# Bias rows on GpSimd instead of TensorE, and the first images and the last weights moved, in a two-layer vision tower on one core

### What does this kernel compute?

```python
h = tok_ref(x, W, b, class_token, pos_embed)          # 64 x 197 x 192
h = h + attn0(layernorm(h))
h = h + expert_ffn(layernorm(h))                      # top 1 of 3, hidden 768
a = softmax_heads(layernorm(h)) @ w_proj.T + b_proj   # 12 heads
h = h + a
x = layernorm(h)
cls, patch = x[:, :6], x[:, 6:]
patch_out = gelu(patch @ fc1_w.T + fc1_b) @ fc2_w.T + fc2_b
hid_all = gelu(einsum("bnd,ahd->bnah", cls, atom_in_w) + atom_in_b)   # 5 atoms
cand = einsum("bnrh,nrdh->bnrd", hid_all[pairs], atom_out_w[dst]) + atom_out_b[dst]
h = h + concat([chosen(cand) * gate_probability, patch_out])
```

### What was edited?

The two bias rows are loaded as a tile of 99 equal rows (`bias_tile`), and GpSimd adds them to `h` once for each image and layer, at the stages maxT and out1_0; VectorE waits for that before it adds the bank. The first pair's patches and tokens are placed behind the attention weights' transposes, ahead of the wait for the late weights, and its first norms among the transposes. The buffers xin, xg and xT become tiles that the atoms' weights later take over: the five input weights and two of the output weights are loaded behind the last pair's tokens, the other three output weights once the input weights are turned. The atoms' transposes use four banks, evicted by VectorE and ScalarE in turn, and all of them come before the atoms' matmuls. Moved code (the loops over `turns` now stand behind the definitions of the stages) is left out below.

```diff
+FIRST_TOKENS = [("x0", 0, 0), ("x1", 0, 0)] + [(name, p, 0) for name in ("tok0", "tok1") for p in range(2)]
+FIRST_NORMS = [("stat1", 0, 0), ("stat1", 1, 0), ("norm1", 0, 0)]
...
-    return [stage for stage in order if stage[:2] not in (("x0", 1), ("x1", 1))]
+    return [stage for stage in order if stage[:2] not in (("x0", 1), ("x1", 1)) and stage not in FIRST_TOKENS + FIRST_NORMS]
...
-        bias_pair = sb("bias_pair", [128, 2, D], F32R)
+        bias_tile = sb("bias_tile", [R, 2, D])
...
-        atom_in_n = [sb(f"atom_in_n{a}", [128, HC, D]) for a in range(ATOMS)]
-        atom_out_n = [sb(f"atom_out_n{a}", [KC, NK, F]) for a in range(ATOMS)]
+        atom_in_n = [(room(xin_room, a, HC * D) if a < 3 else room(xT, a - 3, HC * D)).rearrange("p (c d) -> p c d", c=HC)
+                     for a in range(ATOMS)]
+        out_rooms = [(xg_room, 0), (xg_room, 1), (xin_room, 0), (xin_room, 1), (xT, 0)]
...
+        early_turns = in_turns + [job for jobs in out_turns[:EARLY_OUT] for job in jobs]
+        late_turns = cls_turns + [job for jobs in out_turns[EARLY_OUT:] for job in jobs]
+        atom_turns = early_turns + late_turns
...
         @block.sync
...
+            def load_atoms():
+                for p in range(2):
+                    sp.wait_ge(tok_done[p], PAIRS)
+                for a in range(ATOMS):
+                    sp.dma_start(atom_in_n[a], atom_in_w[a].rearrange("(p c) d -> p c d", c=HC)).then_inc(ld_atom_in, 16)
+                for a in range(EARLY_OUT):
+                    sp.dma_start(atom_out_n[a], atom_out_w[a].rearrange("(k p) f -> p k f", k=NK)).then_inc(ld_atom_in, 16)
+
+            stages("x0", 0, 0)
+            run_stages(sp, stages, store_w1, load_atoms)
...
+            sp.wait_ge(c_turned, len(in_turns))
+            for a in range(EARLY_OUT, ATOMS):
+                sp.dma_start(atom_out_n[a], atom_out_w[a].rearrange("(k p) f -> p k f", k=NK)).then_inc(ld_atom_out, 16)
...
         @block.gpsimd
...
+                if name in ("maxT", "out1_0"):
+
+                    j = int(name == "out1_0")
+                    pool.wait_ge(xn_ready[p], norm_count(3 + j, it))
+                    pool.wait_ge(xn_tail[p], norm_count(3 + j, it))
+                    if j:
+                        pool.wait_ge(cls_stored[p], 32 * it + 64)
+                    pool.nop(nofuse=True)
+                    g.tensor_tensor(h_tiles[p], h_tiles[p], bias_tile[:, j, :].unsqueeze(1).broadcast_to([R, T, D]),
+                                    ALU.add).then_inc(h_biased[p], 1)
...
+            for stage in FIRST_NORMS:
+                stages(*stage)
+            pool.wait_ge(ld_late, 16 * 12)
             run_stages(pool, stages)
...
         @block.tensor
...
-                    t_.matmul(b[0:R, t * D:(t + 1) * D], hidT[p][:, c, t * R:(t + 1) * R], w[:, c, :],
-                              start=(c == 0), stop=False)
-                last = t_.matmul(b[0:R, t * D:(t + 1) * D], ones_pair[:], pair, start=False, stop=True)
+                    last = t_.matmul(b[0:R, t * D:(t + 1) * D], hidT[p][:, c, t * R:(t + 1) * R], w[:, c, :],
+                                     start=(c == 0), stop=(pair is None and c == HC - 1))
+                if pair is not None:
+                    last = t_.matmul(b[0:R, t * D:(t + 1) * D], ones_pair[:], pair, start=False, stop=True)
...
-                                           for gr in range(GROUPS)] + [(ones_pair[:], bias_pair[:, 0, :])])
+                                           for gr in range(GROUPS)])
...
-                    hid_out(p, it, 1, int(name[5]), fc2_wT, bias_pair[:, 1, :])
+                    hid_out(p, it, 1, int(name[5]), fc2_wT, None)
...
+                if j == ATTN_TURNS:
+                    pe.wait_ge(w_placed, ATTN_TURNS)
+                    for stage in FIRST_TOKENS:
+                        stages(*stage)
+                    pe.wait_ge(ld_late, 16 * 12)
+                if j == 10:
+                    for p in range(2):
+                        pe.wait_ge(tok_ready[p], 1)
...
+            pe.wait_ge(ld_atom_in, 16 * (ATOMS + EARLY_OUT))
+            pe.wait_ge(out_ready[0], PAIRS)
+            for n, (ins, _) in enumerate(atom_turns):
+                if n == len(early_turns):
+                    pe.wait_ge(ld_rows, 16)
+                if n == len(early_turns) + len(cls_turns):
+                    pe.wait_ge(ld_atom_out, 16 * (ATOMS - EARLY_OUT))
+                if n >= 4:
+                    pe.wait_ge(c_placed[n % 2], (n - 4) // 2 + 1)
+                turn(ins, all_banks[n % 4], c_turned)
...
-                    accumulate(dst, [(atom_inT[a % 2][:, k, c, :], clsT_v(k, a)) for k in range(NK)]
+                    dst = all_banks[4 + u % 2][:, 0:w].rearrange("p (n b) -> p n b", b=IMAGES)
+                    accumulate(dst, [(atom_inT[a][:, k, c, :], clsT_v(k, a)) for k in range(NK)]
...
         @block.vector
...
                     dve.wait_ge(proj_done[p], it + 1)
+                    dve.wait_ge(h_biased[p], 2 * it + 1)
                     v.tensor_tensor(h[p], b[0][0:R, 0:T * D], h[p], ALU.add).then_inc(h_ready[p], 1)
                 elif name == "out1_1":
                     dve.wait_ge(y_done[p], 2 * it + 2)
-                    dve.wait_ge(cls_stored[p], 32 * it + 64)
+                    dve.wait_ge(h_biased[p], 2 * it + 2)
...
+                if j == ATTN_TURNS:
+                    dve.wait_ge(pos_ready, 1)
+                    for stage in FIRST_TOKENS:
+                        stages(*stage)
+                if j == ATTN_TURNS + 8:
+                    for stage in FIRST_NORMS:
+                        stages(*stage)
...
+            for n, (ins, dst) in enumerate(atom_turns):
+                if n % 2 == 0:
+                    dve.wait_ge(c_turned, n + 1)
+                    v.tensor_copy(dst, all_banks[n % 4][0:ins[0].shape[1], 0:width(ins)]).then_inc(c_placed[0], 1)
...
         @block.scalar
...
             run_stages(act, stages, split_w1)
+            act.wait_ge(cls_ready, 1)
+            for n, (ins, dst) in enumerate(atom_turns):
+                if n % 2:
+                    act.wait_ge(c_turned, n + 1)
+                    s_.activation(dst, all_banks[n % 4][0:ins[0].shape[1], 0:width(ins)], ACT.Copy).then_inc(c_placed[1], 1)
```

More of the change, by code:

```diff
@@ L42 @@
 NCLS, ATOMS = 6, 5
+EARLY_OUT = 2
 EPS = 1e-5
@@ L146, in vit_kernel @@
         fc2_wT = sb("fc2_wT", [128, HC, D])
+        xin_room = sb("xin_room", [128, PS * SIDE])
+        xg_room = sb("xg_room", [128, GRID * PS * PS])
+        xT = sb("xT", [128, 2 * XROWS * GRID + 4])
+        xin = xin_room[0:XROWS, :].rearrange("p (i w) -> p i w", i=PS)
+        xg = xg_room[0:XROWS, :].rearrange("p (x j) -> p x j", x=GRID)
         q_stack = [sb(f"q_stack{p}", [128, HEADS, SP_], F32R) for p in range(2)]
@@ L233, in vit_kernel, with room @@
             probs = [(probs_first[p], sb(f"probs_rest{p}", [R, RING - 2, T, SP_], stack=loop)) for p in range(2)]
[L235 to L236 removed]
+        def room(tile, j, n):
+            return tile[:, j * n:(j + 1) * n]
+        atom_in_n = [(room(xin_room, a, HC * D) if a < 3 else room(xT, a - 3, HC * D)).rearrange("p (c d) -> p c d", c=HC)
+                     for a in range(ATOMS)]
+        out_rooms = [(xg_room, 0), (xg_room, 1), (xin_room, 0), (xin_room, 1), (xT, 0)]
+        atom_out_n = [room(tile, j, NK * F)[0:KC].rearrange("p (k f) -> p k f", k=NK) for tile, j in out_rooms]
         def ring(p, s):
@@ L251, in vit_kernel @@
         coef = sb("coef", [IMAGES, NCLS, 2])
-        atom_inT = [sb(f"atom_inT{a}", [KC, NK, HC, 128]) for a in range(2)]
+        atom_inT = [sb(f"atom_inT{a}", [KC, NK, HC, 128]) for a in range(ATOMS)]
         atom_outT = [sb(f"atom_outT{a}", [128, HC, D]) for a in range(ATOMS)]
@@ L266, in vit_kernel @@
         ld_rows, ld_atom_bias = sem("ld_rows"), sem("ld_atom_bias")
-        ld_atom = [sem(f"ld_atom_{a}") for a in range(ATOMS)]
-        consts, zeros = sem("consts"), sem("zeros")
+        ld_atom_in, ld_atom_out = sem("ld_atom_in"), sem("ld_atom_out")
+        consts, zeros, pos_ready = sem("consts"), sem("zeros"), sem("pos_ready")
         w_turned, w_high, w_placed = sem("w_turned"), sem("w_high"), sem("w_placed")
@@ L275, in vit_kernel @@
         xn_ready, xn_turned, xnT_ready = both("xn_ready"), both("xn_turned"), both("xnT_ready")
-        xn_tail = both("xn_tail")
+        xn_tail, h_biased = both("xn_tail"), both("h_biased")
         xn_high, g_high = both("xn_high"), both("g_high")
@@ L298, in vit_kernel @@
         cls_stored, stored = both("cls_stored"), both("stored")
-        c_turned, c_placed, a_hid, a_gelu = sem("c_turned"), sem("c_placed"), sem("a_hid"), sem("a_gelu")
+        c_turned, c_placed, a_hid, a_gelu = sem("c_turned"), both("c_placed"), sem("a_hid"), sem("a_gelu")
         cand_done, cls_step, cls_pool, cls_exp = (sem("cand_done"), sem("cls_step"), sem("cls_pool"),
@@ L371, in vit_kernel @@
```

(133 more changed lines are left out.)

42 lines of the change are left out of this document (13 added, 29 removed).

### Where does the old version spend its time?

How to read it: one execution, slowest core, us unless ns; L and a number is a source line. 1 busy time by engine, 2 the same in 40 slices (tenths; PEclk the granted TensorE clock), 3 DMA queues, 4 the chain that set the end, 5 groups by cost and what they waited for, 6 DMA issues and landing times.

```text
span 2956.3 us, 64499 instructions
## 1 busy us (share of the span) xinstructions
PE 2754.3 (93%) x23190; PEld 2556.5 (86%) x23190; DVE 1971.1 (67%) x4840; ACT 1389.7 (47%) x2902; POOL 542.3 (18%) x1002
## 2 busy tenths in 40 slices
PE   5799999999999999999999999999999999999868
PEld 4689888988898889889988998899889988988766
DVE  4466776677667666776776667767766777677534
ACT  1345454545554454445445544554555455544421
POOL 1121122122121211221122112211221122111100
PEclk9789999999999999999999999999999999999978
DMA  4313221322232223222322232222213322221230
GB/s 118 115 57 95 92 69 65 94 92 70 81 94 92 62 72 94 91 70 81 94 76 65 86 94 79 76 88 92 69 65 94 93 68 83 93 77 61 72 100 6
DMA packets 101375, 238.87 MB, mean 81 GB/s; under 512 B 24950, under 2 KB 78471, under 8 KB 90316
## 3 DMA queue, kind: packets, MB, share of 16 engines
q1 hardware_dynamic: 101324, 238.18, 26.4%
HBM read 164.70 MB, written 13.82 MB: 60 GB/s over the span
## 4 chain that ended last, share of the span: by engine, by line
PE 76%; DVE 18%; issue 3%; DMA 1%; SPq 1%; ACT 1%; POOL 0%; DVEq 0%; POOLq 0%; ACTq 0%
PE banks L697 24%; PE banks L675 21%; PE banks L734 17%; DVE inv L1124 7%; PE banks L842 5%; PE banks L753 2%; PE banks L715 2%; DVE sums L1122 2%; DVE stats L1007 2%; DVE hx L1020 2%; DVE xnT L1045 1%; DVE hx L1097 1%; PE banks L860 1%; PE banks L638 1%; DVE headT L1126 1%
## 5 line engine op out<-in xcount | busy, mean ns | idle before, releaser
L609 POOL TENSOR_TENSOR var_eps<-moments,eps 99x2 f32<-99x2 f32 x256 | 50.4, 197 | 2204.8 <-DVE moments L1012 2204.8
L1113 DVE TENSOR_REDUCE nmax<-banks 99x4 f32<-99x788 f32 x384 | 361.0, 975 | 128.3 <-PE banks L842 128.0
L1296 ACT ACTIVATE probs_rest<-banks 99x396 f32<-99x396 f32 x512 | 228.7, 500 | 157.8 <-PE banks L860 150.2
L860 PE MATMUL banks<-q_stack,shared 128*99 128x198 f32 x1536 | 257.2, 278 | 30.1 <-ACT probs_first L1296 26.8
L675 PE MATMUL banks<-tok_wT,xT 128*99 128x192 f32 x1536 | 274.7, 330 | 1.8 <-ACT xT L1252 1.8
L1124 DVE RECIPROCAL inv<-sums 128x198 f32<-128x198 f32 x192 | 267.2, 1392 | 6.7
L734 PE MATMUL banks<-fc_wT,hidT 128*99 128x192 f32 x1536 | 270.6, 326 | 0.0
L734 PE MATMUL banks<-w_sb,hidT 128*99 128x192 f32 x1536 | 270.5, 326 | 0.0
L860 PEld LDWEIGHTS banks<-q_stack,shared 128*99 128x99 f32 x1536 | 181.1, 165 | 102.2 <-ACT probs_rest L1296 49.0
L697 PE MATMUL banks<-tokT,fc_wT 128*128 128x198 f32 x1920 | 251.0, 281 | 1.6 <-ACT tokT L1261 1.2
L675 PEld LDWEIGHTS banks<-tok_wT,xT 128*99 128x99 f32 x1536 | 244.9, 168 | 3.2 <-DVE xT L1030 2.3
(11 more groups left out here) (192 smaller groups left out, 5294.8 us busy)
## 6 DMA issues: line engine op xcount, KB each, us to landing
shared<-w_split SPq DMA_DIRECT2D x64, 1152.0 KB
xin<-in_x_dram SPq DMA_DIRECT2D x32, 1176.0 KB
w_sb<-in_L_ffn_W_dram SPq DMA_DIRECT2D x64, 576.0 KB, 5.6
q_stack<-hi SPq DMA_DIRECT2D x128, 148.5 KB, 2.5
shared<-hi SPq DMA_DIRECT2D x128, 148.5 KB, 2.5
q_stack<-low SPq DMA_DIRECT2D x64, 148.5 KB, 2.5
shared<-low SPq DMA_DIRECT2D x64, 148.5 KB, 2.7
out_dram<-hx SPq DMA_DIRECT2D x64, 73.5 KB
```

The lines of the kernel that those rows point to most:

```text
L860: last = t_.matmul(b[s % 2][0:R, kt * SP_:(kt + 1) * SP_], k_stack[p][:, s, kt * R:(kt + 1) * R], q_stack[p][:, s, :], start=True, stop=True)
L1113: v.tensor_reduce(nmax1[p][:, :, 2 * j:2 * j + 2].rearrange("p t h -> p h t"), src, AX, ALU.max, negate=True).then_inc(nmax1_ready[p], 1)
L1296: s_.activation(ring(p, s).rearrange("p k s -> p (k s)"), b[s % 2][0:R, 0:T * SP_], ACT.Exp).then_inc(p1_ready[p], 1)
```

### How fast was the old version?

| what | value |
|---|---|
| time, median of 3 (lowest to highest) | 2952.97 us (2951.82 to 2953.84) |
| profiled execution, its own time / span | 2958.09 / 2956.3 us |
| TensorE matmuls busy | 2754.3 us, 93% of the span |
| VectorE, ScalarE, GpSimd busy | 1971.1 (67%), 1389.7 (47%), 542.3 us (18%) |
| chain of waits: TensorE, VectorE, issue | 76%, 18%, 3% |
| 200 to 2780 us: TensorE busy, granted clock | 2470.34 of 2580 us, 0.98 |

### What was predicted before the run?

The prediction took TensorE to pace the loop, busy 2470.34 of 2580 us. Savings of 18 (loop), 9 (beginning) and 20 us (end) sum to 47: 2953 - 47 = 2906 us, range 2886 to 2930 us.

### Faster or slower?

Faster: a run takes 1.7% less time than it did.

The changed kernel takes 2902.47 us (median of 6 runs, 2898.56 to 2904.86) against 2952.57 us before (6 runs, 2950.28 to 2956.36): 50 us less, ratio 0.9827 with a 95% interval of 0.9815 to 0.9840. The profiled execution has a span of 2902.2 us, 54.1 less than 2956.3.

The account below looks back on a forecast made before the run.

Parts of the forecast that it names:

- 18 us in the loop: Loop: removing 256 bias matmuls from TensorE saves 23 us, of which 18 us remain after new waits and GpSimd's additions.
- 9 in the beginning: Beginning: first images' tokens and norms fill TensorE's idle 6.54 us and remove 5.69 us; 9 us remain after VectorE's part.
- 20 at the end: End: early-loaded weights and alternating evictions cut 68.6 us before the candidates' matmuls to about 48, counted as 20 us.
- some of the 23 us would not arrive: Loop: part of the 23 us from 256 bias matmuls returns as waits for VectorE and ScalarE; GpSimd gets 128 additions.
- The most dangerous case named: Loop: GpSimd's additions delay the other image's rstd, 1 us each, 128 us in all, about 3034 us; chance of slower 0.04.
- the two gaps: Beginning: TensorE's idle 6.54 us for late weights is filled, and 5.69 us before the first normalized tokens' transposes taken out.
- The step on the evictions: End: evictions of the atoms' transposes, 0.56 us each on one engine before, alternate between two; part of the 20 us.
- a wait that it did: End: a remaining wait for the three late weight tiles, included in the expected stretch of about 48 us.

### Why was the forecast right, and where its terms were off?

The kernel became 50 us faster for three reasons, each shown by a run that undoes it or keeps it alone: 256 bias matmuls left TensorE in the loop (17 to 22 us), the last weights were loaded and turned in a better order at the end (about 21 us), and the first images were started earlier (7 to 12 us). Forecast were 2906 us from three savings, 18 us in the loop, 9 in the beginning and 20 at the end; measured were 2902.5 us. By the two traces the terms are 18.3 us between the first and the last expert output (19.3 with the last image), 13.2 in the beginning and 21.4 at the end. That the sum came out within 4 us is in part luck, as the beginning and the end had terms of some 4 and 8 us that the forecast did not name.

**The main cause in the loop: 256 matmuls left an engine that was full.** TensorE was busy for 96% of the loop, and a bias matmul took 0.09 us of the chain of waits. With the biases put back on TensorE, and nothing else, the kernel took 2919.7 instead of 2902.5 us: 17.2 us for 256 matmuls, 67 ns each (with the old beginning 22.1 us, 86 ns each), net of what the additions cost on GpSimd. The view matters here: a bias matmul's own duration in the trace is 386 ns, and 256 of those would be 99 us. The step it adds to the chain, 0.09 us or 23 us in all, gave nearly the right size. Part of the 17.2 us goes with the granted clock. With the biases on TensorE its mean over the span was 0.958 to 0.969, in the changed kernel 0.970 to 0.976. Where the two come nearest (2916.6 us at 0.969, 2904.9 us at 0.970) they are 11.7 us apart. Why the clock was granted more often with fewer matmuls no run here separates. It also makes the 18.3 us of the two traces a weaker number than it looks: from the first expert output to the last residual addition the profiled execution with the biases put back takes 2732.7 us at 0.958, and that of the kernel before, with the same matmuls in the loop, 2721.8 us at 0.964.

**That some of the 23 us would not arrive, since GpSimd and VectorE would give waits back, is not shown.** The loop's part came out at 17 to 22 us, and no wait for GpSimd grew. With GpSimd's additions left out (and the biases missing from the result) the kernel took 2896.2 us, 6.3 us less, with overlapping intervals; but from the first expert output to the last residual addition its trace takes 2698.0 us, and two traces of the same loop with the additions take 2697.4 and 2698.2 us. The most dangerous case named, an addition on GpSimd ahead of the other image's reciprocal deviation (`rstd`), did not happen: VectorE waited 108.8 us in total for it before and 108.4 us after. Waits of VectorE, first before, then after (total us, times, longest):

```profile
DVE hx L1020 <- POOL rstd L611: 108.8, 129, 1.1
```
```profile
DVE hx L1025 <- POOL rstd L636: 108.4, 129, 1.1
```

The additions, 1.01 us each, fall between the deviations, on an engine that is idle for 77% of the span. The Trainium skill, page "GPSIMD Engine Reference", section "Engine selection", calls GpSimd about twice as slow as VectorE for elementwise operations with two inputs; the trace agrees (1014 ns against VectorE's 558 ns for an addition of the same 99x384, one operand of which is in PSUM there). The slower engine was the better place, since its time was free and TensorE's was not. The same page, section "Specifications", names contention over the shared SBUF interfaces with VectorE's instructions that run in a 2-port perf mode or have two SBUF inputs. Here no group of VectorE's instructions changed its mean by more than about 5 ns when the additions were taken out, but the kernel hardly tests it: of the 73 us in which an addition and an instruction of VectorE run at the same time, 72 are reductions and other instructions that read a bank of PSUM. One of the 384 normalizations of `h`, which read SBUF, lies almost wholly under an addition (2695.69 us, 930 ns of overlap), and it took 1045 ns; without the additions none takes over 615 ns. First the changed kernel, then the one without the additions (shortest, median, longest in ns):

```profile
L1025 DVE TENSOR_SCALAR hx<-hx,moments,rstd x384: 301/372/1045, 119.7 to 2807.5; 99x192 f32<-99x192 f32 x128, 99x64 f32<-99x64 f32 x64
```
```profile
L1015 DVE TENSOR_SCALAR hx<-hx,moments,rstd x384: 299/372/615, 118.6 to 2801.2; 99x192 f32<-99x192 f32 x128, 99x64 f32<-99x64 f32 x64
```

So the place of the additions matters as much as their length: each waits until its image's normalization is done, after which VectorE mostly reads PSUM.

**The beginning was undersized: 9 us forecast, 13.2 measured to the first expert output.** The forecast added up the two gaps, 6.54 us for the late weights and 5.69 us ahead of the first normalized tokens, and took off a part for VectorE. That much was right: TensorE's waits ahead of the first normalized tokens fell from 32.3 to 20.9 us, by 11.4 us. Both gaps went and a wait of 3.6 us for VectorE ahead of the first patches shrank to 0.8 us, while 2.5 us for VectorE just ahead of the normalized tokens and 1.56 us among the transposes are new. What the forecast left out is that the transposes of the late weights would take less time themselves: from the first to the end of the last 17.0 us before (24.89 to 41.92) and 13.2 us after (34.46 to 49.27, less the 1.56 us wait), 3.8 us less. Behind the tokens' matmuls they began at the high level: up to 43.40 us the granted clock was 0.98 and two transposes of the first shared layer's weights took 0.43 us, from there on it was 0.50 and they took 0.69 us, which is what they took all along before. (The profile has no entry on the clock for that stretch before, so the level there is inferred from these durations.) The first normalized tokens were turned 15.2 us sooner (58.09 against 73.25 us), and 2 us of that were given back by the first expert output. Taking the new beginning away cost 12.3 us with the biases on TensorE and 7.4 us with them on GpSimd, so that 7 to 12 us arrive at the end of the kernel.

**The end was right in size, 20 us forecast, 21.4 in the traces and 20.8 when the end alone was changed, and it needs the early loading; but the parts were not those forecast.** With only these seven loads put back behind the loop, TensorE stood still for 21.3 us, the stretch from the last residual addition to the candidates (the matmuls of the atoms' second layer) took 66.0 instead of 47.2 us, 18.8 of the 21.4 us, and the kernel took 2917.1 us, 14.6 more. The step on the evictions failed: alternating them between two engines was named as a part of the gain, and with all of them on VectorE the stretch is 47.2 us again and the kernel took 2899.3 us. Before, with two banks, the chain of waits went to and fro between three transposes (0.34 us) and a copy (0.56 us); with four banks VectorE alone makes a copy in 0.47 us, while TensorE goes on. The order "all transposes, then all matmuls" had an effect that the forecast did not name, and it took the place of what the evictions did not give. The 120 matmul records of the atoms' first layer took 27.8 us before (4.57 + 1.16 + 3.74 + 4.95 + 5.98 + 7.41 us in the chain of waits), in pieces between transposes, and 19.7 us after, in one piece. The stretches show it (us, busy us and count of each engine, granted clock, DMA share, GB/s), first before, then after:

```profile
2880.42:2901.63 21.21, 19.85 (x96) 16.54 (x96) 7.78 (x14) 4.41 (x12) 0.00 (x0) 0.68 0.12 20
2901.63:2920.54 18.91, 17.13 (x73) 15.63 (x73) 11.51 (x12) 5.09 (x13) 0.08 (x1) 0.73 0.00 0
```
```profile
2840.45:2846.94 6.49, 5.79 (x36) 5.66 (x37) 2.89 (x6) 1.97 (x4) 0.00 (x0) 0.63 0.00 0
2846.94:2866.66 19.72, 19.11 (x120) 16.18 (x121) 14.02 (x14) 11.71 (x31) 4.41 (x1) 1.00 0.00 1
```

Before, the granted clock lay between the levels of 1.2 and 2.4 GHz on average (0.68 and 0.73); after, the whole piece ran at 2.4 GHz. So of the 21.4 us, 8.1 are these matmuls, and 13.3 are everything ahead of them: 40.8 us of waits, transposes and copies before, 27.5 us after. The two do not add up with the 18.8 us for the loading, because the new order needs it: with the loads late, the matmuls ran just as fast (19.7 us at 1.00), but all seven tiles had to land before the first transpose, where two tiles had been enough before. What early loading gives with the old order was not run, nor was the order alone. Not all of the end is won yet: TensorE still stands for 3.58 us with four full banks, since VectorE waits for the last rows' store (3.08 us) before its first copy, a wait that the forecast did not name, and for 5.04 us until the three late tiles land, a wait that it did.

### What carries over to other kernels?

Price an instruction that leaves a full engine by the step it takes in the chain of waits (0.09 us here, against 0.067 to 0.086 us measured), not by its duration (0.386 us), and look for its new place where the engine's wait list shows idle time at that point of the order, even if the operation is slower there. Weights of a tail belong under the last iteration as soon as a buffer that the loop no longer needs can hold them; without it 18.8 of 21.4 us were lost here, while splitting the evictions over two engines gave nothing that could be measured. Put the matmuls of a tail in one piece behind its transposes, rather than in small pieces between them: 19.7 instead of 27.8 us for the same 120 here. When several parts are changed together, cut both traces at events that they share: the cuts gave 13, 19 and 21 us, and undoing the parts gave 7 to 12, 17 to 22 and 21 us. And take more than one trace before a few microseconds are given a cause: traces of the same loop were 5 us apart here.

### What was not expected of the hardware?

- VectorE's copies of 96x384 from PSUM took 0.56 us each with gaps between them, and 9.38 us for 20, 0.47 us each, without gaps.
- With the seven loads late, TensorE stood idle for 21.3 us at a granted clock of 0.57, its next 96 transposes were granted 0.79, and the first-layer matmuls of the atoms, which follow in one piece, 1.00. In the changed kernel, after a wait of 5.0 us, the last 36 transposes were granted 0.63 and the same matmuls 1.00. In small pieces between transposes, in the kernel before, the stretches that hold them were granted 0.68 and 0.73.
- A normalization of 99x192 out of SBUF on VectorE that ran under an addition on GpSimd took 1045 ns instead of at most 615 ns, while VectorE's reductions out of PSUM took 977 to 982 ns on average under such additions and 974 to 975 ns otherwise.
- Runs of one and the same kernel differ with the granted clock: with the biases on TensorE 2934.0 us at 0.958 and 2916.6 us at 0.969. A difference of a few microseconds between two kernels has to be read beside it.
